# A different order of VectorE's work in the second half of a unit: a two-layer graph attention kernel on one Trainium2 core

## The chip, the core and the metric

The kernel runs on one core of a Trainium2 chip. Its time is the device time of one launch in microseconds (us). A measurement of this kernel is a median of several launches. The profile is of one other launch, taken with the hardware profiler, and has a time of its own.

## What is computed

The input is 64 graphs of S = 128 nodes with H = 384 features (x) and an adjacency matrix each (adj). Two layers run one after the other on every graph, and then a residual layer normalisation closes:

```python
for l in range(2):
    m_left  = h @ W_left[l].T;  m_right = h @ W_right[l].T
    u_left  = h @ m_left.T / sqrt(H);  u_right = h @ m_right.T / sqrt(H)
    u = u_left * triu(adj) + u_right * swap(triu(adj, 1))
    e = exp(u) * adj
    attention = e / (sum(e, 2) + 1e-10)
    ctx = attention @ (h @ W_lin[l].T + b_lin[l])
    h = relu(layer_norm(ctx, ln_a[l], ln_b[l]))   # std with ddof=1, eps 1e-3 on it
out = layernorm(x + h)                            # eps 1e-5 on the variance
```

## The kernel before

**Tiling.** Four graphs form a group (G = 4; an index q or a half p = q // 2 names them), and 16 groups are worked through as 8 pairs. A *unit* is one layer of one group; a pair has four units, u = 0 and 1 (layer 0 of its two groups) and u = 2 and 3 (layer 1 of them). All four compute engines run the same sequence of `step(pair, u, ...)`, each with the order of its own instructions written out by hand; semaphores tie them together. An engine executes strictly in that order, so an instruction that waits holds up everything behind it.

**What one step holds.** The step of unit k does the matrix products of unit k ("this"), the softmax, context and layer normalisation of unit k-1 ("before"), and for u = 0 and 1 also the residual and the last normalisation of a group whose layer 1 ended one unit earlier ("before2"). It also prepares the transposed features of unit k+1 ("after"). TensorE's products are made from float32 numbers split in a high and a low part, three products each (L287 to L289), so that every tile that TensorE reads is first split: ScalarE writes the high part, VectorE or GpSimd the low one.

**TensorE's order in a step.** `values(0..2)` (ps_v), `projection(0)` (ps_n), `context(0)` (ps_c), `values(3)`, contexts 1 to 3 alternating with projections 1 to 3, projections 4 and 5, then `scores` (ps_u) for chunks 0 and 1 of q = 0 and 2, the three groups of `transposes` for the next unit (L381; of x_in in u = 0 and 3), the scores with chunk 2, the adjacency's transposes (L391, u = 0 and 3 only), and the last scores. The scores with chunk 2 wait for all six low parts of n (`need(pe, dve_nlo, 6 * k + 2 * chunks[-1] + 2)`); `values(2)` waits for the first value tile of the unit to be read out of PSUM (dve_vb, L660).

**ScalarE's order in the second half.** n_high(3), normalize(2), n_high(4), normalize(3), n_high(5), then the high parts of h. The two normalizes (L510) wait for `shift`, which VectorE writes in `layernorm_scalars` (L687 den2, L691 gain, L693 shift); so n_high(4) and n_high(5) (L503) stand behind `shift` too.

**GpSimd's order there.** `power_rstd` (L936), `power_std` (L942), in u = 0 and 1 two mask products (L1000, 128x512 each), then in u = 0 and 3 `affine(2)` and `affine(3)`, each a product (L950) and a sum (L952), which wait for ScalarE's normalizes. In the next step it begins with times_adj(0) (L916), which waits for ScalarE's exponent, and that for VectorE's `masked(0)`.

**VectorE.** Its pieces in the second half: `n_low(3..5)` (L666), `final_apply(0..3)` (L745, y_out, u = 0 and 1), `centre(0)`, `centre(1)` (L709) and `affine(0)`, `affine(1)` (L717), the centring and affine of layer 1 for two of the four graphs (u = 0 and 3), `normalize(0)`, `normalize(1)` (L699, u = 1 and 2), the scalars, and `h_split(0..2)` (L762, L766: low parts of the next unit's features, which wait for ScalarE's high parts). The next step then begins with `masked(0)` (L646, L652), `v_bias(0)` (L660, vb), `masked(1)`, `v_bias(1)`, and in u = 0 and 1 `residual(0)` (L729), which reads what `affine(0)` wrote. SyncE stores y_out once all four final_apply are done; the next final_apply(0) waits for that store.

Of the kernel before, what the change touches and what calls it, by code (L numbers as in the profile page):

```python
# [14 lines left out]
def gnn_resnorm_kernel(nc, x, adj, w_left, w_right, w_lin, b_lin, ln_a, ln_b, out):  # L15
# [15 lines left out]
    G = 4  # L31
# [12 lines left out]
    with ExitStack() as ctx:  # L44
# [131 lines left out]
        def need(eng, s, n):  # L176

            if not isinstance(n, int) or n > 0:
                eng.wait_ge(s, n)
# [440 lines left out]
        def _(dve):  # L620
# [12 lines left out]
            def step(pair, u, this, after, before, before2):  # L633
# [5 lines left out]
                i = 2 * pair + (0 if u == 3 else -1)  # L639
# [23 lines left out]
                def n_low(o):  # L663
                    ch, side = divmod(o, 2)
                    need(dve, act_nhi, 6 * k + o + 1)
                    nc.vector.tensor_tensor(n_lo[:, ch, :, side, :],  # L666
                                            ps_n[o % 2][:, :].rearrange("p (q i) -> p q i", q=G),
                                            n_hi[:, ch, :, side, :].bitcast(F32),
                                            ALU.subtract).then_inc(dve_nlo, 1)
# [5 lines left out]
                def aggregate():  # L675
                    need(dve, dve_bn, 4 * k)
                    need(dve, dve_den2, k - 1)

                    nc.vector.tensor_scalar(den[:, :], c_sb[pb][:, :, H], 1e-10, 1e-3, ALU.add, ALU.mult)\
                        .then_inc(dve_den, 1)  # L680
                    for q in range(G):
                        nc.vector.bn_aggr(mv[:, q, :], bn[:, q, :]).then_inc(dve_mv, 1)  # L682
# [13 lines left out]
                def normalize(q):  # L696

                    c = c_sb[pb][:, q, 0:H]
                    nc.vector.tensor_scalar(c, c, mv[:, q, 0:1], gain[:, q:q + 1],  # L699
                                            ALU.subtract, ALU.mult).then_inc(dve_norm, 1)  # L700

                def centre(q):

                    if q == 0:
                        need(dve, dve_mv, 4 * k)
                        if isinstance(pair, int) and k == 3:
                            dve.wait_ge(d_small, 16 * 4)
                    c = c_sb[pb][:, q, 0:H]
                    nc.vector.scalar_tensor_tensor(c, c, mv[:, q, 0:1], a1_bc[:, :],  # L709
                                                   ALU.subtract, ALU.mult).then_inc(dve_za, 1)  # L710

                def affine(q, group):


                    c = c_sb[group % 2 if isinstance(group, int) else pb][:, q, 0:H]
                    need(dve, dve_za, 2 * group + q + 1)
                    nc.vector.scalar_tensor_tensor(c, c, gain[:, q:q + 1], b1_bc[:, :],  # L717
                                                   ALU.mult, ALU.add).then_inc(dve_z, 1)
# [22 lines left out]
                def final_apply(q):  # L741
                    if q == 0:
                        need(dve, pool_rstd, j + 1)
                        need(dve, d_out, 16 * (j + 1))
                    nc.vector.tensor_scalar(y_out[:, q, :], c_sb[hb][:, q, 0:H], fmv[:, q, 0:1],  # L745
                                            rstd[:, q:q + 1], ALU.subtract, ALU.mult)\
                        .then_inc(dve_out, 1)
# [4 lines left out]
                def h_split(c):  # L752

                    src = t_bank[c][:, :] if u in (0, 3) else h_full[:, c, :]
                    src = src.rearrange("p (q i) -> p q i", q=G)
                    hi = hT_hi[pb][:, c, :, :]
                    n = 2 * pair + u - 1
                    if u in (0, 3):
                        need(dve, act_thi, high_parts + c + 1)
                    elif c < 2:  # L760
                        need(dve, act_h, 3 * n + c + 1)
                        nc.vector.tensor_copy(hi, src).then_inc(dve_thi, 1)  # L762
                        need(dve, dve_thi, 2 * n + c + 1)
                    else:
                        need(dve, act_thi, high_parts + 1)
                    nc.vector.tensor_tensor(hT_lo[pb][:, c, :, :], src, hi.bitcast(F32),  # L766
                                            ALU.subtract).then_inc(dve_tlo, 1)
# [93 lines left out]
                if before:  # L861
                    stats(3)
                    aggregate()
                if before2:
                    final_apply(0)
                if this:
                    n_low(3)
                if before and u in (0, 3):
                    centre(0)
                    centre(1)  # L870
                if before:
                    layernorm_scalars()
                if before and u in (1, 2):
                    normalize(0)
                    normalize(1)
                if before and u in (0, 3):
                    affine(0, i)
                    affine(1, i)
                if before2:
                    final_apply(1)  # L880
                if this:
                    n_low(4)
                if before2:
                    final_apply(2)
                if this:
                    n_low(5)
                if before2:
                    final_apply(3)
                if first_unit:
                    wlin_lo_parts(1)  # L890
                    w_lo_part(1, 0, c_sb[1][:, 0:KC, 0:H])
# [1 line left out]
                if after:  # L893
                    for c in range(KC):
                        h_split(c)

            nc.vector.memset(half[:, :], 0.5)
            nc.vector.memset(mhalf[:, :], -0.5)

            for i in range(2):  # L900
                nc.vector.memset(v_hi[i][:, :, H:HV].bitcast(F32), 1.0)
                last = nc.vector.memset(v_lo[i][:, :, H:HV].bitcast(F32), 0.0)
            last.then_inc(dve_const, 1)
            run(dve, step)

        @block.gpsimd
# [141 lines left out]
```

## Time and profile before

| | us |
|---|---|
| median of 3 launches (903.75 to 905.79) | 903.84 |
| time of the profiled launch | 907.64 |
| its span, first to last instruction | 905.9 |
| TensorE matmuls busy | 864.2 |
| VectorE busy | 623.1 |
| ScalarE busy | 403.2 |
| GpSimd busy | 384.9 |

Times within the trace are us from the start of the span. "PE" is TensorE, "DVE" VectorE, "ACT" ScalarE, "POOL" GpSimd. A timeline row gives start, duration, engine, line of the code, operation, the tile written and the tiles read, and how many like it were merged (x2). What stands in brackets is how long the engine was idle before it and what ended that. The duration of a VectorE instruction reaches some hundredths past the start of the one behind it, so the pace of a chain is read from start to start.

### The profile page before, as it was taken

Reading aid. Unit: us, or ns where it says so; the run is one execution under the profiler, and the core shown is the slowest. Engines: PE = TensorE matmul, PEld = TensorE weight load, DVE = VectorE, ACT = ScalarE, POOL = GpSimd, SP = SyncE. Lnnn points to the kernel's source line nnn. Section 1 sums busy time; section 2 is a strip of 40 time slices with the busy share of each in tenths; the row PEclk is TensorE's granted clock in tenths of the full one; section 3 lists DMA queues with packets and bytes.
Section 4 is the critical chain, followed back from the end, with each engine's and each line's share of the span. In section 5 each row is a group of like instructions: output and inputs, shape, how many; then the busy total and the mean of one; then the engine's idle time right before and its main releaser. Section 6 shows DMA issues by size and latency. Waiting matters only on the chain.

```text
span 905.9 us, 13618 instructions
## 1 busy us (share of the span) xinstructions
PE 864.2 (95%) x4898; PEld 787.9 (87%) x4898; DVE 623.1 (69%) x1344; ACT 403.2 (45%) x780; POOL 384.9 (42%) x409
## 2 busy tenths in 40 slices
PE   8999999999999999999999999999999999999990
PEld 7899998999989998899988999899998999989880
DVE  3565578765786568765788557785578765777567
ACT  3545444544345444454444444345444544344440
POOL 1323356414554336533544335533456414554234
PEclk9999999999999999999999999999999999999995
DMA  9200012300032011210123001230012300100001
GB/s 318 83 13 1 1 36 82 116 1 23 21 115 76 1 36 60 93 47 1 36 82 105 13 1 35 82 117 1 1 36 82 117 2 1 36 36 35 2 0 69
DMA packets 36449, 45.56 MB, mean 50 GB/s; under 512 B 1952, under 2 KB 36256, under 8 KB 36384
## 3 DMA queue, kind: packets, MB, share of 16 engines
q1 hardware_dynamic: 36384, 44.70, 14.7%
q8 instruction: 39, 0.64, 0.3%
q14 instruction: 26, 0.21, 0.1%
HBM read 32.12 MB, written 12.58 MB: 49 GB/s over the span
## 4 chain that ended last, share of the span: by engine, by line
PE 88%; DVE 8%; issue 1%; ACT 1%; DMA 1%; POOL 0%; POOLq 0%; DVEq 0%
PE ps_n L287 13%; PE ps_n L288 13%; PE ps_n L289 13%; PE ps_v L287 7%; PE ps_v L289 7%; PE ps_v L288 7%; PE ps_u L287 5%; PE ps_u L289 5%; PE ps_u L288 5%; PE ps_c L289 2%; PE ps_c L288 2%; PE ps_c L287 2%; DVE c_sb L709 2%; DVE y_out L745 1%; DVE c_sb L717 1%
## 5 line engine op out<-in xcount | busy, mean ns | idle before, releaser
L666 DVE TENSOR_TENSOR n_lo<-ps_n,n_hi 128x512 fp32r<-128x512 f32 x192 | 132.6, 691 | 145.9 <-ACT n_hi L503 144.7
L929 POOL TENSOR_TENSOR v_lo<-vb,v_hi 128x384 fp32r<-128x384 f32 x128 | 134.9, 1055 | 119.4 <-ACT v_hi L491 103.2
L503 ACT ACTIVATE n_hi<-ps_n 128x512 fp32r<-128x512 f32 x192 | 113.9, 593 | 142.3 <-PE ps_n L289 140.6
L916 POOL TENSOR_TENSOR ex<-ex,adjT 128x256 f32<-128x256 f32 x64 | 47.4, 740 | 199.1 <-ACT ex L479 199.1
L287 PE MATMUL ps_v<-wlinT_hi,hT_hi 128*128 128x384 f32 x384 | 129.0, 336 | 0.3 <-DVE wlinT_lo L623 0.3
L289 PE MATMUL ps_v<-wlinT_hi,hT_lo 128*128 128x384 f32 x384 | 128.7, 335 | 0.0
L288 PE MATMUL ps_v<-wlinT_lo,hT_hi 128*128 128x384 f32 x384 | 128.6, 335 | 0.0
L287 PE MATMUL ps_u<-n_hi,hT_hi 128*128 128x256 f32 x384 | 113.6, 296 | 12.2 <-DVE n_lo L666 12.2
L491 ACT ACTIVATE v_hi<-vb 128x384 fp32r<-128x384 f32 x128 | 66.7, 522 | 115.8 <-DVE vb L660 113.3
L660 DVE TENSOR_TENSOR vb<-ps_v,b_bc 128x384 f32<-128x384 f32 x128 | 70.9, 554 | 67.5 <-PE ps_v L289 67.5
L287 PE MATMUL ps_n<-hT_hi,wL_hi 128*128 128x512 f32 x288 | 112.4, 390 | 1.1 <-DVE n_lo L666 1.1
L289 PE MATMUL ps_n<-hT_hi,wL_lo 128*128 128x512 f32 x288 | 113.1, 393 | 0.0
L288 PE MATMUL ps_n<-hT_lo,wL_hi 128*128 128x512 f32 x288 | 112.9, 392 | 0.0
L287 PE MATMUL ps_n<-hT_hi,wR_hi 128*128 128x512 f32 x288 | 112.6, 391 | 0.0
L288 PE MATMUL ps_n<-hT_lo,wR_hi 128*128 128x512 f32 x288 | 112.6, 391 | 0.0
L289 PE MATMUL ps_n<-hT_hi,wR_lo 128*128 128x512 f32 x288 | 112.2, 390 | 0.0
L289 PE MATMUL ps_u<-n_hi,hT_lo 128*128 128x256 f32 x384 | 109.8, 286 | 0.0
L288 PE MATMUL ps_u<-n_lo,hT_hi 128*128 128x256 f32 x384 | 109.6, 285 | 0.0
L673 DVE BATCH_NORM_STATS2 bn<-c_sb 128x6 f32<-128x384 f32 x128 | 70.5, 553 | 29.1 <-ACT c_sb L496 29.1
L287 PEld LDWEIGHTS ps_u<-n_hi,hT_hi 128*128 128x128 f32 x384 | 74.3, 194 | 15.1 <-DVE n_lo L666 13.9
L942 POOL TENSOR_TENSOR std<-mv,half 128x4 f32<-128x4 f32 x32 | 34.3, 1072 | 119.9 <-DVE mv L682 119.9
L510 ACT ACTIVATE c_sb<-c_sb,shift,gain 128x384 f32<-128x384 f32 x64 | 44.9, 704 | 84.0 <-DVE shift L693 84.0
(113 smaller groups left out, 1807.1 us busy)
## 6 DMA issues: line engine op xcount, KB each, us to landing
x_in<-in_x_dram SPq DMA_DIRECT2D x16, 768.0 KB, 6.0
out_dram<-y_out SPq DMA_DIRECT2D x15, 768.0 KB, 3.6
x_res<-in_x_dram SPq DMA_DIRECT2D x14, 768.0 KB, 4.6
adj_in<-in_adj_dram SPq DMA_DIRECT2D x16, 256.0 KB, 2.8
c_sb<-in_L_gnn_W_left_dram SPq DMA_DIRECT2D x2, 576.0 KB, 6.5
y_out<-in_L_gnn_W_right_dram SPq DMA_DIRECT2D x2, 576.0 KB, 7.0
out_dram<-y_out SPq DMA_DIRECT2D x2, 384.0 KB, 2.6
c_sb<-in_L_gnn_W_lin_dram SPq DMA_DIRECT2D x1, 576.0 KB, 5.6
```

The costliest lines, as they stand in the source:

```text
L287: nc.tensor.matmul(dst, s_hi, m_hi, start=first, stop=False)
L288: nc.tensor.matmul(dst, s_hi, m_lo, start=False, stop=False)
L289: return nc.tensor.matmul(dst, s_lo, m_hi, start=False, stop=last)
L491: nc.scalar.activation(v_hi[buf][:, q, 0:H], vb[:, q % 2, :], ACT.Copy)\
L503: nc.scalar.activation(n_hi[:, ch, :, side, :], ps_n[o % 2][:, :].rearrange("p (q i) -> p q i", q=G), ACT.Copy).then_inc(act_nhi, 1)
L510: nc.scalar.activation(c_sb[pb][:, q, 0:H], c_sb[pb][:, q, 0:H], ACT.Identity, bias=shift[:, q:q + 1], scale=gain[:, q:q + 1])\
L660: nc.vector.tensor_tensor(vb[:, q % 2, :], ps_v[q % 2][:, 0:H], b_bc[:, layer if this else 1, :], ALU.add).then_inc(dve_vb, 1)
L666: nc.vector.tensor_tensor(n_lo[:, ch, :, side, :], ps_n[o % 2][:, :].rearrange("p (q i) -> p q i", q=G), n_hi[:, ch, :, side, :].bitcast(F32),
L673: nc.vector.bn_stats(bn[:, q, :], c_sb[pb][:, q, 0:H]).then_inc(dve_bn, 1)
L916: nc.gpsimd.tensor_tensor(ex[:, p], ex[:, p], adjT[pb][:, 2 * p:2 * p + 2, :], ALU.mult)\
L929: nc.gpsimd.tensor_tensor(v_lo[buf][:, q, 0:H], vb[:, q % 2, :], v_hi[buf][:, q, 0:H].bitcast(F32), ALU.subtract)\
L942: nc.gpsimd.tensor_tensor(std[:, :], mv[:, :, 1], half[:, :], ALU.pow)\
```

## The change

Only VectorE's order in the second half of a step changes; no instruction is added or removed, and none changes its operands. The last normalisation's applies no longer stand between the low parts of n: one stays ahead of n_low(5), three go behind the h splits. Layer 1's centring and affine (two graphs, u = 0 and 3) go behind them as well. `layernorm_scalars` now follows n_low(3) directly.

```diff
                     aggregate()
-                if before2:
-                    final_apply(0)
                 if this:
                     n_low(3)
-                if before and u in (0, 3):
-                    centre(0)
-                    centre(1)
                 if before:
                     layernorm_scalars()
                 if before and u in (1, 2):
                     normalize(0)
                     normalize(1)
-                if before and u in (0, 3):
-                    affine(0, i)
-                    affine(1, i)
-                if before2:
-                    final_apply(1)
                 if this:
                     n_low(4)
                 if before2:
-                    final_apply(2)
+                    final_apply(0)
                 if this:
                     n_low(5)
-                if before2:
-                    final_apply(3)
...
                 if after:
                     for c in range(KC):
                         h_split(c)
+                if before2:
+                    for q in range(1, G):
+                        final_apply(q)
+                if before and u in (0, 3):
+                    centre(0)
+                    centre(1)
+                    affine(0, i)
+                    affine(1, i)
```

## Rows read from the trace of the kernel before

**Rows 1.** Page, busy time by engine (us, share of the span, instructions).
```profile
PE 864.2 (95%) x4898; PEld 787.9 (87%) x4898; DVE 623.1 (69%) x1344; ACT 403.2 (45%) x780; POOL 384.9 (42%) x409
```

**Rows 2.** Waits: us in total, times, longest.
```profile
PE ps_u L287 <- DVE n_lo L666: 12.2, 7, 1.8
```

**Rows 3.** Timeline of TensorE, end of a unit u = 3 and start of the next.
```profile
439.57 0.60 PE L381 MATMUL ps_v<-ident,x_in 128*128 128x128 f32 x4
439.93 0.36 PE L287 MATMUL ps_u<-n_hi,hT_hi 128*128 128x256 f32 x1
...
446.44 0.33 PE L287 MATMUL ps_v<-wlinT_hi,hT_hi 128*128 128x384 f32 x1
...
450.09 0.34 PE L287 MATMUL ps_c<-v_hi,e_hi 128*128 128x386 f32 x1
```

**Rows 4.** Timeline of TensorE, the same place in the unit u = 0 behind it.
```profile
466.35 0.60 PE L381 MATMUL ps_v<-ident,x_in 128*128 128x128 f32 x4
468.70 0.39 PE L287 MATMUL ps_u<-n_hi,hT_hi 128*128 128x256 f32 x1 [1.75 <-DVE n_lo L666]
```

**Rows 5.** Timeline of VectorE in that unit u = 0.
```profile
461.40 2.95 DVE L709 SCALAR_TENSOR_TENSOR c_sb<-c_sb,mv,a_bc 128x384 f32<-128x384 f32 x2
...
465.81 1.17 DVE L745 TENSOR_SCALAR y_out<-c_sb,fmv,rstd 128x384 f32<-128x384 f32 x1
...
467.97 0.68 DVE L666 TENSOR_TENSOR n_lo<-ps_n,n_hi 128x512 fp32r<-128x512 f32 x1
468.57 0.47 DVE L745 TENSOR_SCALAR y_out<-c_sb,fmv,rstd 128x384 f32<-128x384 f32 x1
468.96 0.68 DVE L766 TENSOR_TENSOR hT_lo<-ps_t,hT_hi 128x512 fp32r<-128x512 f32 x1
```

**Rows 6.** Timeline of ScalarE in that unit.
```profile
464.87 0.71 ACT L510 ACTIVATE c_sb<-c_sb,shift,gain 128x384 f32<-128x384 f32 x1 [4.11 <-DVE shift L693]
465.49 0.57 ACT L503 ACTIVATE n_hi<-ps_n 128x512 fp32r<-128x512 f32 x1
...
466.56 0.58 ACT L503 ACTIVATE n_hi<-ps_n 128x512 fp32r<-128x512 f32 x1
```

**Rows 7.** Timeline of GpSimd in that unit.
```profile
461.06 1.29 POOL L1000 TENSOR_TENSOR mask<-adjT,side_of 128x512 f32<-128x512 f32 x1
462.32 1.61 POOL L1000 TENSOR_TENSOR mask<-adj_in,side_of 128x512 f32<-128x512 f32 x1
465.66 1.10 POOL L950 TENSOR_TENSOR c_sb<-c_sb,a_bc 128x384 f32<-128x384 f32 x1 [1.73 <-ACT c_sb L510]
466.83 1.00 POOL L952 TENSOR_TENSOR c_sb<-c_sb,b_bc 128x384 f32<-128x384 f32 x1
```

**Rows 8.** Timeline of VectorE in the unit u = 1 that follows.
```profile
490.24 0.96 DVE L687 SCALAR_TENSOR_TENSOR den<-std,den 128x4 f32<-128x4 f32 x1
...
491.45 1.00 DVE L693 SCALAR_TENSOR_TENSOR shift<-mv,gain 128x4 f32<-128x4 f32 x1
```

**Rows 9.** Timeline of GpSimd in that unit u = 1.
```profile
489.89 1.29 POOL L1000 TENSOR_TENSOR mask<-adjT,side_of 128x512 f32<-128x512 f32 x1
491.15 1.28 POOL L1000 TENSOR_TENSOR mask<-adj_in,side_of 128x512 f32<-128x512 f32 x1
```

**Rows 10.** Timeline of VectorE, unit u = 3; then the starts of two units.
```profile
434.62 1.14 DVE L709 SCALAR_TENSOR_TENSOR c_sb<-c_sb,mv,a_bc 128x384 f32<-128x384 f32 x2
...
442.00 0.69 DVE L646 TENSOR_TENSOR um<-ps_u,mask 128x512 f32<-128x512 f32 x1 [0.15 <-PE ps_u L289]
...
445.08 0.56 DVE L660 TENSOR_TENSOR vb<-ps_v,b_bc 128x384 f32<-128x384 f32 x1 [1.93 <-PE ps_v L289]
...
500.28 0.56 DVE L660 TENSOR_TENSOR vb<-ps_v,b_bc 128x384 f32<-128x384 f32 x1 [0.62 <-PE ps_v L289]
```

**Rows 11.** Timeline of GpSimd, end of unit u = 3 and start of the next.
```profile
439.23 0.87 POOL L950 TENSOR_TENSOR c_sb<-c_sb,a_bc 128x384 f32<-128x384 f32 x1
...
447.55 1.06 POOL L922 TENSOR_TENSOR e_lo<-ex,e_hi 128x256 fp32r<-128x256 f32 x1
```

## Prediction

> **What bounds the kernel now.** I read the busy times first: TensorE's matmuls fill 864.2 us of the span, VectorE 623.1 us [rows 1]. TensorE is the bound wherever it is fed, so the question is where it is not. The list of waits has one such place of any weight: TensorE waits 12.2 us in 7 times for a low part of n, at most 1.8 us each [rows 2]. Seven is the number of units u = 0 that have the last normalisation beside layer 1's (pairs 1 to 7).
>
> The timeline of TensorE gives the true loss. Where nothing is late, in u = 3, the scores restart 0.36 us after the start of the last group of transposes; in u = 0 they restart 2.35 us after it [rows 3, 4]. That is 1.99 us per pair (the 1.75 us of the bracket and the pipe filling again), 7 x 1.99 = 13.9 us in all. More than this the change cannot give back by this route.
>
> What is late there is read backwards. TensorE restarts 0.73 us after the start of n_low(5), 467.97 to 468.70 [rows 4, 5]. In front of it stand, on VectorE, the two centrings (2.95 us for a pair that takes 1.14 us in u = 3 [rows 5, 10]), the scalars, two affines, and two applies, one of which took 1.17 us where another took 0.47 [rows 5]. ScalarE's high parts 4 and 5 sit behind `shift` too: it was idle 4.11 us until it came [rows 6]. Both long VectorE times have one explanation in the rows: GpSimd's mask products run from 461.06 to 463.93, while the centrings are at work, and the apply issued at 465.81 ended at 466.98, 0.22 us after the GpSimd product of 465.66 to 466.76 [rows 5, 7]. A VectorE instruction that reads two SBUF tensors, or an apply, stands still until the GpSimd instruction that was there first is through.
>
> **The change, part by part (u = 0, pairs 1 to 7).**
>
> *The scalars move ahead of the centrings.* The scalars now begin where centre(0) began, 461.40 [rows 5]; std is ready by then, since GpSimd started its masks at 461.06, behind it [rows 7]. The model for what follows is u = 1, which has this order already: there den2 begins 0.35 us after the first mask product, as here 0.34 us, is held until that product ends, and shift is held until the second ends: 491.15 + 1.28 = 492.43 against 491.45 + 1.00 = 492.45 [rows 8, 9]. So shift is done 2.21 us after den2's start, at 463.61. It does not come 2.9 us earlier (the centrings' whole price), only 1.2: the masks hold whatever stands there. ScalarE's normalize(2) starts at about 463.65 in place of 464.87, and its high parts move by the same 1.22 us: n_hi(4) ends at 464.84, n_hi(5) at 467.14 - 1.22 = 465.92 [rows 6].
>
> *n_low(4), apply(0), n_low(5).* n_low(4) starts at 464.87 and occupies 0.60 us (467.97 to 468.57 [rows 5]). final_apply(0) would start at 465.48 and, unhindered, take 0.39 us to the next start, which lets n_low(5) go at 465.95, bound by its high part. But GpSimd is early as well: its affine(2) starts 0.79 us after normalize(2)'s start (465.66 against 464.87 [rows 6, 7]), so at 464.44; its product takes 0.87 us with VectorE out of its way [rows 11], and its sum begins 0.07 us later (466.83 against 466.76 [rows 7]), at 465.38: a tenth before the apply. The sum lasts 0.87 to 1.00 us, the apply ends 0.22 us later at 466.47 to 466.60, and n_low(5) starts 0.08 us before that, at about 466.45. TensorE restarts at 467.18; unhindered it would at 466.35 + 0.36 = 466.71. Left of the wait: 0.47 us. The Trainium skill, SBUF — State Buffer, section "Who interferes with whom", has it that the pair of ports which VectorE shares with GpSimd is an exclusive lock, and whoever issues first keeps it for the whole instruction; by that rule the 0.1 us by which GpSimd leads costs the whole 0.47 us, and if the apply led, nothing. The rows above (1.17 against 0.47 us) agree.
>
> *Behind the splits.* From 466.45: n_low(5) and three splits at 0.60 each (2.40), three applies at 0.39 (468.57 to 468.96 [rows 5]; 1.17), two centrings and two affines at 0.53 (half of 1.14 less the overlap [rows 10]; 2.12). masked(0) starts at 472.1. Before, it could start about as soon as its scores were there, as in the unit behind u = 3 (0.15 us of waiting [rows 10]). In this tail GpSimd has nothing left: its affines end near 468.5, and its next work waits for masked(0). Hence the uncontended prices.
>
> What is late next is v_bias(0). masked(0) with its sum takes 1.15 us (442.00 to 443.15, where the wait of 1.93 us before 445.08 begins [rows 10]), v_bias(0) 0.56 us: the value tile is read out at 472.14 + 1.15 + 0.56 = 473.85. TensorE's values(2) wants it 6.51 us after its restart (439.93 to 446.44 [rows 3]), at 473.69. With 0.05 us for the signal (468.65 to 468.70 [rows 4, 5]) that is a new wait of 0.21 us. context(0) is no problem: it comes 10.16 us after the restart, at 477.3; the low part e_lo it needs ended 6.61 us after masked(0)'s start in the unit behind u = 3 (447.55 + 1.06 against 442.00 [rows 3, 10, 11]), so at 478.7 by that; but 1.93 us of those 6.61 were VectorE's wait for the values, which ScalarE and GpSimd sat through as well, so 476.8. The slack is 0.5 us, and TensorE's own 0.2 us adds to it.
>
> *u = 3 (pairs 0 to 6).* n_low(5) was not late. Centrings and affines, 2.12 us, go behind the splits: masked(0) starts at about 441.8 + 2.1 = 443.9, v_bias(0) at 445.05, when its values arrive anyway at 445.08 [rows 10]. Cost 0.
>
> *u = 1 (pairs 1 to 7).* High parts 4 and 5 stay where `shift` puts them. Three applies, 1.17 us, go behind the splits; v_bias(0) had 0.62 us of waiting [rows 10], so it is 0.55 us late, and TensorE's slack at values(2) is 446.44 - 445.64 = 0.80 us [rows 3, 10]. Cost 0; without that slack it would be 0.55 us x 7 = 3.9 us. u = 2, the first pair's u = 0 and the last unit keep their order. The store of y_out leaves 1 to 3 us later; the next final_apply(0) that waits for it comes some 24 us after it. Cost 0.
>
> **Sum.** Per pair 1.99 - 0.47 - 0.21 = 1.31 us, times 7 = 9.2 us. The profiled launch took 907.64 us, 3.8 us (0.42%) above the median shown; its like would be 898.4. From the median, 903.84 - 9.2 = 894.6. Measuring this kernel tells about 0.3% (2.7 us) from no change.
>
> **Rivals.**
> - *The apply goes first (or costs nothing).* The race is 0.1 us wide. Then TensorE restarts at 466.71 with no wait. The splits are bound by ScalarE's high part of h, ready at 466.75, and end at 468.55; masked(0) at 471.84, the tile read at 473.55, values(2) due at 473.22: 0.38 us late. Per pair 1.61, in all 11.3 us: 892.6. Chance 0.25. If the new wait were absent too, 13.9 us: 889.9. Chance 0.07.
> - *The scalars gain nothing.* If den2 and shift were held longer than in u = 1, so that shift stays at 464.83, n_low(5) still waits for a high part that ends at 467.14, plus an apply held by GpSimd's sum. n_low(5) then starts at about 467.6 instead of 467.97, and the new wait at values(2) takes 0.2 of the 0.4 us: about 1 us in all, 902.8, no change. Against it stands u = 1, equal to a hundredth. Chance 0.07.
> - *The seven instructions behind the splits become the path (slower).* They lie ahead of masked(0), whose products feed ScalarE, GpSimd and context(0). At the contended prices (a centring 2.95 / 2 = 1.48 instead of 0.53, an apply 1.08 instead of 0.39 [rows 5]) the tail is 4 x 0.95 + 3 x 0.69 = 5.9 us longer; TensorE would wait 5.9 more per pair in u = 0 alone, and the time be 894.6 + 7 x 5.9 = 936. It decides from 1.31 us more per pair, about a fifth of that. Against it: GpSimd is out of work there. Chance 0.06, for the slow side as a whole.
> - *Half-way*: the new waits (values(2), context(0)) cost 0.5 us more than the 0.21 counted, since the slack at context(0) is thin: 898. Chance 0.13.
>
> **How the numbers follow.** Forecast 0.42 for 894.6 (its own range 893 to 896), the rest as above. The range leaves out the no-change and slower cases and half of the lowest: 890.5 to 898.5. Faster by over 0.3%: 0.42 + 0.25 + 0.07 + 0.13, 0.87; within 0.3%: 0.07; slower 0.06.
>
> **What would show it.** In the profile after: TensorE's wait for n_lo falls from 12.2 us to about 2 or 3, with 7 waits still listed if the apply is held (its duration then near 1.1 us), none if not. `shift` ends 1.2 us earlier in u = 0, and ScalarE's longest wait for it falls to about 2.9. A new TensorE wait at ps_v for vb appears, 7 times 0.2. VectorE's wait of 1.93 before v_bias(0) is gone in the units behind u = 0 and 3. Centrings run at 0.6 us everywhere. The forecast is wrong if masked(0), not n_low(5), turns out to set when TensorE goes on.

## The result, and the profile after

The change makes the kernel faster, by about half of what was forecast. The changed kernel takes 900.16 us (median of 5 launches, 899.35 to 900.56), the kernel before, run beside it, 904.15 us (median of 5, 903.75 to 907.78): ratio 0.9946, 95% interval 0.9932 to 0.9960. Forecast were 894.6 us and a range of 890.5 to 898.5. A second comparison on another occasion (the last experiment below) gave 899.26 us and 0.9943 (0.9926 to 0.9960).

How much TensorE itself won per pair is read from its restarts in u = 0. These are rows of the changed kernel's timeline of TensorE, for two neighbouring pairs, with the two later places that the text comes to:

```profile
357.66 0.39 PE L287 MATMUL ps_u<-n_hi,hT_hi 128*128 128x256 f32 x1 [0.32 <-DVE n_lo L666]
...
464.44 0.60 PE L381 MATMUL ps_v<-ident,x_in 128*128 128x128 f32 x4
465.36 0.39 PE L287 MATMUL ps_u<-n_hi,hT_hi 128*128 128x256 f32 x1 [0.32 <-DVE n_lo L666]
...
471.97 0.44 PE L287 MATMUL ps_v<-wlinT_hi,hT_hi 128*128 128x384 f32 x1
...
473.64 0.39 PE L287 MATMUL ps_n<-hT_hi,wL_hi 128*128 128x512 f32 x1
...
480.96 0.42 PE L287 MATMUL ps_c<-v_hi,e_hi 128*128 128x386 f32 x1 [0.37 <-ACT c_sb L496]
```

The first of these restarts in the kernel before (the second is in [rows 4]), and its projection(0) behind the second:

```profile
360.34 0.39 PE L287 MATMUL ps_u<-n_hi,hT_hi 128*128 128x256 f32 x1 [1.76 <-DVE n_lo L666]
...
476.80 0.39 PE L287 MATMUL ps_n<-hT_hi,wL_hi 128*128 128x512 f32 x1
```

A pair took 468.70 - 360.34 = 108.36 us and now takes 465.36 - 357.66 = 107.70 us: 0.66 us less, 4.6 us over the seven pairs. That agrees with the medians (4.0) and the ratio (4.9). The forecast was 1.31 us per pair. The start after the last transposes is now 0.92 us where it was 2.35 and would be 0.36 without a wait, so 1.43 us of the 1.99 were won there. Something behind it gave 0.77 back. The waits of TensorE in the changed kernel (us in total, times, longest) name what:

```profile
PE ps_c L287 <- ACT c_sb L496: 2.5, 7, 0.4
PE ps_u L287 <- DVE n_lo L666: 2.2, 7, 0.3
PEld ps_v L287 <- DVE vb L660: 1.6, 7, 0.2
```

The second and third lines were forecast, each with its seven times (PEld is TensorE's loading of weights). The first was not: TensorE waits in every pair before context(2), until ScalarE has copied context(1) out of PSUM (L496, `c_copy(1)`). The kernel before has no such line.

The page line of busy time, to compare with [rows 1]:

```profile
PE 864.6 (96%) x4898; PEld 785.4 (87%) x4898; DVE 621.3 (69%) x1344; ACT 403.9 (45%) x780; POOL 376.6 (42%) x409
```

The same work in a shorter span; it does not show the new wait. VectorE in that u = 0 of the changed kernel, and the start of the next unit:

```profile
459.50 0.82 DVE L687 SCALAR_TENSOR_TENSOR den<-std,den 128x4 f32<-128x4 f32 x1
...
460.57 1.00 DVE L693 SCALAR_TENSOR_TENSOR shift<-mv,gain 128x4 f32<-128x4 f32 x1
462.83 0.69 DVE L666 TENSOR_TENSOR n_lo<-ps_n,n_hi 128x512 fp32r<-128x512 f32 x1 [1.26 <-ACT n_hi L503]
463.43 1.27 DVE L745 TENSOR_SCALAR y_out<-c_sb,fmv,rstd 128x384 f32<-128x384 f32 x1
464.63 0.68 DVE L666 TENSOR_TENSOR n_lo<-ps_n,n_hi 128x512 fp32r<-128x512 f32 x1
...
467.02 1.25 DVE L745 TENSOR_SCALAR y_out<-c_sb,fmv,rstd 128x384 f32<-128x384 f32 x3
468.19 1.14 DVE L709 SCALAR_TENSOR_TENSOR c_sb<-c_sb,mv,a_bc 128x384 f32<-128x384 f32 x2
469.25 1.14 DVE L717 SCALAR_TENSOR_TENSOR c_sb<-c_sb,gain,b_bc 128x384 f32<-128x384 f32 x2
470.31 0.68 DVE L646 TENSOR_TENSOR um<-ps_u,mask 128x512 f32<-128x512 f32 x1
...
471.36 0.55 DVE L660 TENSOR_TENSOR vb<-ps_v,b_bc 128x384 f32<-128x384 f32 x1
...
478.04 0.79 DVE L729 SCALAR_TENSOR_TENSOR c_sb<-c_sb,x_res 128x384 f32<-128x384 f32 x1
...
479.33 0.54 DVE L660 TENSOR_TENSOR vb<-ps_v,b_bc 128x384 f32<-128x384 f32 x1
```

GpSimd beside it:

```profile
462.39 1.02 POOL L946 TENSOR_TENSOR c_sb<-c_sb,a_bc 128x384 f32<-128x384 f32 x1 [0.84 <-ACT c_sb L510]
463.49 1.00 POOL L948 TENSOR_TENSOR c_sb<-c_sb,b_bc 128x384 f32<-128x384 f32 x1
```

Up to here the forecast's steps stand. `shift` is held until the second mask product ends and is done 2.07 us after den2's start (forecast 2.21), not earlier. The first apply ends 0.21 us after GpSimd's sum (463.49 + 1.00 against 463.43 + 1.27), with 1.27 us where 0.47 are needed, and n_low(5) is late by it. The order of the two is not the one forecast, though: the apply's row starts at 463.43, 0.06 us ahead of the sum's at 463.49 (0.05 or 0.06 in all seven pairs), and it was held all the same. The tail of seven runs at uncontended prices (1.14 us for a pair against 2.95 in [rows 5]). v_bias(0) costs TensorE 0.18 us at values(2) (forecast 0.21): the first matmul after it comes 6.61 us behind the restart, where the forecast reckoned 6.51, and projection(0), which follows values(2), comes 8.28 us behind it (473.64 - 465.36), where it was 8.10 (476.80 - 468.70).

The miss lies further on. ScalarE in the changed kernel, ahead of context(2):

```profile
475.62 0.42 ACT L484 ACTIVATE e_hi<-ex 128x256 fp32r<-128x256 f32 x1 [1.59 <-POOL ex L912]
...
479.91 0.53 ACT L491 ACTIVATE v_hi<-vb 128x384 fp32r<-128x384 f32 x1 [2.60 <-DVE vb L660]
480.34 0.47 ACT L496 ACTIVATE c_sb<-ps_c 128x386 f32<-128x386 f32 x1
```

and in the kernel before, with context(2) on TensorE in the last line:

```profile
482.42 0.53 ACT L491 ACTIVATE v_hi<-vb 128x384 fp32r<-128x384 f32 x1 [2.30 <-DVE vb L660]
482.85 0.47 ACT L496 ACTIVATE c_sb<-ps_c 128x386 f32<-128x386 f32 x1
...
483.60 0.34 PE L287 MATMUL ps_c<-v_hi,e_hi 128*128 128x386 f32 x1
```

ScalarE makes `v_high(3)` ahead of `c_copy(1)`, and v_high(3) waits for v_bias(3) on VectorE. Before, the copy ended at 483.32 and context(2) began at 483.60, with 0.15 us for the signal (480.81 to 480.96 in the changed kernel): a slack of 0.13 us. Counted from TensorE's restart, v_bias(3) now starts 13.97 us after it (479.33 - 465.36) instead of 13.15 (481.85 in the kernel before, 468.70): 0.82 us late against a slack of 0.13, and of that TensorE's own delay at values(2) covers 0.18. The rest, about 0.5 us, is the new wait. How the lateness travels is in the chain that ended last (start, duration, what):

```profile
474.85 0.74 POOL ex L912
...
475.94 0.51 ACT v_hi L491
476.45 0.49 ACT n_hi L503
...
476.96 0.69 DVE n_lo L666
477.66 0.47 DVE bn L673
478.12 0.71 DVE c_sb L729
...
479.33 0.55 DVE vb L660
```

From the late masked(0) and masked(1) it goes to GpSimd's products, over ScalarE's e_high(1) and v_high(2) to n_high(0), back to VectorE's n_low(0), and there through stats(0) (L673) and residual(2), which meets GpSimd and takes 0.79 us (0.54 in the kernel before), to v_bias(3). Of the 0.82 us, 0.58 are there when n_low(0) starts (11.60 us after the restart, 11.02 before), and 0.25 come from the longer residual(2).

### The profile page after: what moved, and what is told of

Read it like the earlier page. It is cut to its first block, busy times and chain, and to the rows that moved or that the text cites. A ratio compares the mean times of both kernels' runs of the same rounds, so it can differ in the third digit from the quotient of the medians.

```text
span 898.1 us, 13618 instructions
## 1 busy us (share of the span) xinstructions
PE 864.6 (96%) x4898; PEld 785.4 (87%) x4898; DVE 621.3 (69%) x1344; ACT 403.9 (45%) x780; POOL 376.6 (42%) x409
## 4 chain that ended last, share of the span: by engine, by line
PE 78%; DVE 12%; issue 4%; ACT 3%; POOL 3%; POOLq 0%; DVEq 0%; ACTq 0%
PE ps_n L287 12%; PE ps_n L288 12%; PE ps_n L289 12%; PE ps_v L287 6%; PE ps_v L289 6%; PE ps_v L288 6%; PE ps_u L289 4%; PE ps_u L288 4%; PE ps_u L287 4%; PE ps_c L287 2%; PE ps_c L289 2%; PE ps_c L288 2%; DVE y_out L745 2%; DVE hT_lo L766 2%; ACT n_hi L503 1%
## 5 line engine op out<-in xcount | busy, mean ns | idle before, releaser
L673 DVE BATCH_NORM_STATS2 bn<-c_sb 128x6 f32<-128x384 f32 x128 | 70.5, 553 | 29.1 <-ACT c_sb L496 29.1
L938 POOL TENSOR_TENSOR std<-mv,half 128x4 f32<-128x4 f32 x32 | 32.3, 1008 | 119.5 <-DVE mv L682 119.5
L287 PEld LDWEIGHTS ps_v<-wlinT_hi,hT_hi 128*128 128x128 f32 x384 | 72.3, 188 | 2.8 <-DVE vb L660 1.6
```

The costliest lines, as they stand in the source:

```text
L287: nc.tensor.matmul(dst, s_hi, m_hi, start=first, stop=False)
L673: nc.vector.bn_stats(bn[:, q, :], c_sb[pb][:, q, 0:H]).then_inc(dve_bn, 1)
L938: nc.gpsimd.tensor_tensor(std[:, :], mv[:, :, 1], half[:, :], ALU.pow)\
```

## The experiments

All times are medians of 4 to 6 launches; each ratio is to the kernel before, run beside it. The restart is TensorE's first score with chunk 2 in u = 0. Losses per pair are read from TensorE's timeline against the pace of its own matmuls. The diffs of e1 and e2 are against the kernel before, the others against the changed kernel; `...` marks lines left out.

**e1: the applies alone.**

```diff
                     aggregate()
-                if before2:
-                    final_apply(0)
...
-                if before2:
-                    final_apply(1)
                 if this:
                     n_low(4)
                 if before2:
-                    final_apply(2)
+                    final_apply(0)
                 if this:
                     n_low(5)
-                if before2:
-                    final_apply(3)
...
+                if before2:
+                    for q in range(1, G):
+                        final_apply(q)
```

> Only the applies are moved; centring, affine and scalars keep their old place. Theory T (each TensorE wait is set by the nearest VectorE event: n_low(5), then masked(0) and the chain behind it): n_low(5) starts about 0.8 us earlier than in the kernel before, bound by ScalarE's high part, so the wait for n_lo loses 1.2 us per pair instead of 2.0; the tail behind the splits is three applies (1.2 us), too short to delay values(2) or context(2). The third wait of the changed kernel (context(2) for ScalarE's copy) is absent. Gain 0.8 us x 7 = 5.6 us: about 898.3. Rival R (the wait at context(2) comes from a backlog of VectorE that any apply behind the splits brings): the wait at context(2) is there, 0.3 to 0.5 us, and the gain is 2 to 3 us.

Measured 897.70 us, 0.9916 (0.9898 to 0.9933): faster than the whole change by 2.5 us (by the pace of the pairs in the traces, 107.43 us against 107.70, by 1.9). The only TensorE wait of the three is that for n_lo:

```profile
PE ps_u L287 <- DVE n_lo L666: 5.7, 7, 0.8
```

Nearly half of the old waiting for n_lo is left (5.7 of 12.2 us, [rows 2]), and yet it is the better kernel: a tail of three applies costs nothing later.

**e2: scalars, centring and affine alone.**

```diff
-                if before and u in (0, 3):
-                    centre(0)
-                    centre(1)
                 if before:
                     layernorm_scalars()
...
-                if before and u in (0, 3):
-                    affine(0, i)
-                    affine(1, i)
...
                         h_split(c)
+                if before and u in (0, 3):
+                    centre(0)
+                    centre(1)
+                    affine(0, i)
+                    affine(1, i)
```

> Only the scalars, centring and affine are moved; the applies keep their old place. T: shift comes 1.2 us earlier as in the changed kernel, n_low(5) is held by one apply as there (TensorE loses about 0.5 us), and the tail is 2.1 us instead of 3.3, so masked(0) comes about 0.8 us earlier: the waits at values(2) and context(2) go or nearly go. Loss per pair 0.5 to 0.7 instead of 2.0, gain 9 to 10 us: 894 to 895. R: the wait at context(2) stays at about 0.5 us and the gain is 6 us or less.

Measured 895.62 us, 0.9891 (0.9873 to 0.9909). The waits at values(2) and for c_copy(1) are gone from TensorE's list, that for n_lo stays (3.4 us, 7 times). Each part alone gains more than both together: what they share is the room ahead of masked(0), which three or four instructions fit into and seven do not.

**e3: the tail cut short.**

```diff
                     for q in range(1, G):
-                        final_apply(q)
+                        final_apply(q, 8)
                 if before and u in (0, 3):
-                    centre(0)
-                    centre(1)
-                    affine(0, i)
-                    affine(1, i)
+                    centre(0, 8)
+                    centre(1, 8)
+                    affine(0, i, 8)
+                    affine(1, i, 8)
```

The three functions take the number of columns here, so 376 of 384 columns of these instructions are left out and the output is wrong: the run tells only what the length of the tail costs. It is cut in u = 1 and u = 3 too.

> The changed kernel with the three applies, two centrings and two affines behind the splits cut to 8 of their 384 columns (the other columns are left out of the computation; a memset of one quarter of y_out is added at the start). T: with the tail gone, the waits at values(2) and context(2) vanish, the wait for n_lo stays as it is (0.56 us per pair): loss per pair 0.56, gain against the kernel before 10 us, 894. R: the wait at context(2) stays; gain 6 to 7 us.

Measured 894.32 us, 0.9879 (0.9861 to 0.9896). Both later waits vanish, the one for n_lo is as in the changed kernel (2.3 us, 7 times). So the tail's length is the cause of both, worth 5.8 us against the changed kernel by the medians and 5.3 by the traces (a pair takes 106.95 us for 107.70).

**e4: no apply between the low parts.** `final_apply(0)` moves from ahead of n_low(5) to the head of the tail.

```diff
                 if this:
                     n_low(4)
-                if before2:
-                    final_apply(0)
                 if this:
                     n_low(5)
...
-                    for q in range(1, G):
+                    for q in range(G):
                         final_apply(q)
```

> The changed kernel with final_apply(0) behind the splits too. T: the apply held by GpSimd's sum was all that kept n_low(5), so the wait for n_lo vanishes and TensorE restarts 0.5 us earlier; but masked(0) starts at the same time as in the changed kernel, since the apply is only moved behind the splits. So what is won at the scores is lost at values(2) (0.6 to 0.8 us there instead of 0.17), and the time is that of the changed kernel, 900 within 1 us. A rival that takes the first wait as a loss of its own gives 0.5 x 7 = 3.5 us less: 896.5.

Measured 901.56 us, 0.9958 (0.9944 to 0.9972): 1.4 us slower than the changed kernel, a little outside the 1 us expected. The wait for n_lo is gone, and the one at values(2) has grown, with the place and size expected (the first matmul behind it comes 0.67 us late each time):

```profile
PE ps_v L287 <- DVE vb L660: 3.5, 7, 0.5
PE ps_c L287 <- ACT c_sb L496: 2.4, 7, 0.4
```

A wait that was removed at the scores came back two stages later. Four applies behind the splits also cost 0.23 us at values(2) in the unit behind u = 1 (26.58 us from restart to restart for 26.35). That is the whole of the difference: u = 0 loses 1.34 us here and 1.33 in the changed kernel, and 7 x 0.23 = 1.6 us.

**e5: the work where VectorE was idle.** This is meant to beat both.

```diff
                     aggregate()
+                if before2:
+                    for q in range(1):
+                        final_apply(q)
                 if this:
                     n_low(3)
                 if before:
                     layernorm_scalars()
+                if before and u in (0, 3):
+                    centre(0)
+                    centre(1)
...
                 if this:
                     n_low(4)
-                if before2:
-                    final_apply(0)
-                if this:
                     n_low(5)
...
                     for q in range(1, G):
                         final_apply(q)
                 if before and u in (0, 3):
-                    centre(0)
-                    centre(1)
                     affine(0, i)
                     affine(1, i)
```

> The scalars stay ahead of the centrings, but work goes where VectorE was idle: final_apply(0) back ahead of n_low(3) (0.57 to 0.94 us idle there), both centrings directly behind the scalars (1.26 us idle there in the changed kernel), nothing between n_low(4) and n_low(5); behind the splits three applies and two affines, 2.2 us instead of 3.3. Theory T (TensorE loses only what n_low(5), v_bias(0) and the chain from masked(0) to context(2) are late): n_low(5) is then bound by ScalarE's high part, no wait for n_lo; masked(0) starts about 4.0 us after TensorE's restart, under the 4.16 us which cost nothing with only the centring moved. No loss, 13 to 14 us faster than the kernel before: 890 to 891, the fastest so far. Rival: it is the total of VectorE's work between n_low(3) and context(2) that counts, not its place; then it ends at 894 to 896.

Measured 891.03 us, 0.9842 (0.9824 to 0.9859). All three waits are gone: TensorE restarts 0.36 us after the last transposes, the pace it keeps in [rows 3].

```profile
460.41 0.60 PE L381 MATMUL ps_v<-ident,x_in 128*128 128x128 f32 x4
460.77 0.38 PE L287 MATMUL ps_u<-n_hi,hT_hi 128*128 128x256 f32 x1
```

VectorE there: apply(0) at its short price, the centrings in what was idle time, masked(0) 4.06 us after the restart (4.95 in the changed kernel).

```profile
453.84 0.45 DVE L745 TENSOR_SCALAR y_out<-c_sb,fmv,rstd 128x384 f32<-128x384 f32 x1
...
457.61 1.14 DVE L709 SCALAR_TENSOR_TENSOR c_sb<-c_sb,mv,a_bc 128x384 f32<-128x384 f32 x2
...
464.83 0.68 DVE L646 TENSOR_TENSOR um<-ps_u,mask 128x512 f32<-128x512 f32 x1
```

The rival, that only the total of VectorE's work from n_low(3) on counts, expected 894 to 896 and falls: one apply has left that stretch, but both centrings are still in it, and they cost nothing where VectorE was idle.

**e6: a second apply early.** As e5, with `for q in range(2): final_apply(q)` ahead of n_low(3) and the other two in the tail.

> As the run before, with final_apply(1) ahead of n_low(3) too; the tail is 1.8 us. T: nothing left to gain, the same time within 0.5 us, unless final_apply(1) meets GpSimd's power (1.0 us) and holds n_low(3) by 0.3 us, which the scalars, held by the mask products in any case, do not pass on. Rival: 2 us less than the run before, if a shorter tail still pays.

Measured 890.62 us, 0.9838 (0.9821 to 0.9856): the same as e5. Nothing is left to gain on this route.

**e7: the centrings and affines one stage later.**

```diff
                 if this:
                     v_bias(1)
+                if before2:
+                    centre(0, hb, k - 1)
+                    centre(1, hb, k - 1)
+                    affine(0, j, hb)
+                    affine(1, j, hb)
...
-                if before and u in (0, 3):
-                    centre(0)
-                    centre(1)
-                    affine(0, i)
-                    affine(1, i)
```

`centre` and `affine` are given the tiles of the unit before here.

> The changed kernel with the two centrings and two affines moved on, behind v_bias(1) of the next unit. masked(0) then starts 2.1 us earlier, so this tells whether the wait at context(2) hangs on masked(0) or on when VectorE comes to v_bias(3). If on masked(0): the waits at values(2) and context(2) both vanish, and only that for n_lo is left: 894. If on v_bias(3) (its value tile has to be read, then ScalarE works v_high(3) before c_copy(1), and context(2) waits for that copy): VectorE idles over 1 us before v_bias(0) and has the 2.1 us still to do before n_low(0), so v_bias(3) comes 0.9 us later than in the changed kernel; values(2) does not wait, context(2) waits 1.3 to 1.5 us: about 5 us slower than the changed kernel, 905.

Measured 948.43 us, 1.0470 (1.0442 to 1.0497). The expectation had the direction, and neither the place nor the size. The long waits, 2.4 us each, are before context(1), one place ahead of the expected one; only five of the 19, of 0.4 us, are before context(2):

```profile
PE ps_c L287 <- ACT c_sb L496: 36.2, 19, 2.4
```

TensorE goes straight from values(3) into such a wait, so the product behind it is context(1). The last two lines are ScalarE beside it:

```profile
501.42 0.34 PE L289 MATMUL ps_v<-wlinT_hi,hT_lo 128*128 128x384 f32 x1
504.19 0.59 PE L287 MATMUL ps_c<-v_hi,e_hi 128*128 128x386 f32 x1 [2.44 <-ACT c_sb L496]
...
502.65 0.52 ACT L491 ACTIVATE v_hi<-vb 128x384 fp32r<-128x384 f32 x1 [3.21 <-DVE vb L660]
...
503.56 0.48 ACT L496 ACTIVATE c_sb<-ps_c 128x386 f32<-128x386 f32 x1
```

It is the same chain one graph earlier. The moved work stands ahead of v_bias(2); ScalarE makes v_high(2) from that, and n_high(0), ahead of c_copy(0); and context(1) waits for this copy. Three things had been left out of the expected size: the work comes late behind u = 3 as well as behind u = 0, so there are 14 long waits; four instructions that cost 2.1 us in the tail take 4.0 us (496.51 to 500.48) where GpSimd is at work; and TensorE then runs at half clock for a stretch after most of them (below). VectorE there:

```profile
494.48 0.56 DVE L660 TENSOR_TENSOR vb<-ps_v,b_bc 128x384 f32<-128x384 f32 x1 [1.21 <-PE ps_v L289]
...
496.51 1.89 DVE L709 SCALAR_TENSOR_TENSOR c_sb<-c_sb,mv,a_bc 128x384 f32<-128x384 f32 x2
498.32 2.23 DVE L717 SCALAR_TENSOR_TENSOR c_sb<-c_sb,gain,b_bc 128x384 f32<-128x384 f32 x2
500.48 1.09 DVE L729 SCALAR_TENSOR_TENSOR c_sb<-c_sb,x_res 128x384 f32<-128x384 f32 x1
```

masked(0) came early here (VectorE stood idle for 1.21 us behind it, until the values came), and the waits for a copy were there all the same. So such a wait needs no late masked(0): any work that VectorE has to do before a v_bias brings it. That context(2) of the changed kernel hangs on v_bias(3) is tested by e9, not by this run.

**e8: the one apply before n_low(4).** `final_apply(0)` moves up by one place, from between n_low(4) and n_low(5) to ahead of n_low(4).

> The changed kernel with final_apply(0) ahead of n_low(4), not behind it: there VectorE is idle 1.26 us and GpSimd has not begun its affines. T with the port theory: the apply takes 0.47 us instead of 1.27, n_low(5) is bound by ScalarE's high part, no wait for n_lo, and the splits end 0.4 us earlier. TensorE is 0.56 us earlier at its restart and VectorE only 0.4 us earlier at masked(0), so the later waits grow by 0.15 us and the gain is 0.4 us per pair: 897.3. If the apply's length has nothing to do with GpSimd it stays at 1.27 us here and n_low(4) is not hindered: 900.

Measured 897.52 us, 0.9913 (0.9894 to 0.9933). The wait for n_lo is gone (TensorE restarts 0.36 us after the last transposes), and the apply is back at 0.47 us, so its 1.27 us were GpSimd's doing:

```profile
459.58 0.47 DVE L745 TENSOR_SCALAR y_out<-c_sb,fmv,rstd 128x384 f32<-128x384 f32 x1
```

**e9 and e10: one swap on ScalarE.** e9 is the changed kernel with c_copy(1) ahead of v_high(3); e10 is the changed kernel beside it.

```diff
+                if before:
+                    c_copy(1)
                 if this:
                     v_high(3)
                 for q in range(1, G):
-                    if before:
+                    if before and q > 1:
                         c_copy(q)
```

> The changed kernel with one swap on ScalarE: c_copy(1) stands ahead of v_high(3), no longer behind it, so that it does not wait for v_bias(3). If context(2) waits because VectorE comes late to v_bias(3) and ScalarE's order passes that on, the wait at context(2) vanishes and those for n_lo (0.3 by its bracket) and values(2) stay: 0.5 us per pair less, 3.7 us faster than the changed kernel, about 896.5. If context(2) waits for something else (its own e_lo, or PSUM), the wait stays under another name and the time is 900.

> The changed kernel once more, beside the kernel with the swap on the same chip: 900 within 1 us, all three waits of TensorE as in its first profile.

Measured 896.12 us, 0.9903 (0.9888 to 0.9918), and 899.26 us, 0.9943 (0.9926 to 0.9960): 3.1 us apart, 3.7 expected. The traces have 0.58 us per pair (107.12 us against 107.70), 4.1 us in all, and e9's profiled launch lost 0.9 us more than e10's ahead of its first restart. The line for context(2) is gone from e9's list; the other two are what they were. VectorE is as late at v_bias(3) as in the changed kernel (13.97 us after the restart), and it costs nothing, since the copy no longer stands behind it.

## Why the prediction was wrong

Point by point, per pair:

- *1.99 us are lost at the scores in u = 0, and no more can be won by this route*: right. e5 and e6 win 14.4 and 14.8 us by launches, somewhat more than the 13.9 for a reason given in the last section, and their TensorE shows no loss at these places.
- *`shift` comes 1.2 us earlier, held by the mask products*: right, from the neighbouring unit's rows. It ends 2.87 us ahead of the last transposes (461.57 to 464.44), where it ended 1.52 ahead (464.83 to 466.35).
- *The first apply is held by GpSimd's sum, 0.47 us of the wait stay*: right. Measured 0.56, and e8 shows GpSimd as the cause. The forecast saw a race of 0.1 us here, with no wait if the apply led. By the rows the apply did start first, by 0.06 us, and was held; GpSimd's start times are rough, so who really led stays open. Of the rule of the Trainium skill cited there (SBUF — State Buffer, "Who interferes with whom") the traces bear out that the VectorE instruction stands still until the other is through, 1.27 us against 0.47, and in e7 1.89 and 2.23 us for pairs that take 1.14 alone; that whoever issues first wins, these rows do not show.
- *The tail at uncontended prices, v_bias(0) late, a new wait of 0.21 us at values(2)*: right, measured 0.18 us.
- *What is late next*: this step failed. The prediction followed masked(0) to v_bias(0) and to context(0), found 0.5 us of slack there and stopped. It never asked about v_bias(3) and context(2), where the kernel before had 0.13 us. The lateness of 0.8 us went past context(0), through ScalarE's and GpSimd's queues back to VectorE, and stopped TensorE there for 0.53 us more. e9 puts that place at 3.1 us in all by launches (4.1 by traces), e3 both later waits at 5.8 us (5.3 by traces). With this term the sum is 1.99 - 0.56 - 0.18 - 0.53 = 0.72; the three products of context(2) take 0.08 us longer behind their wait (0.61 us against 0.53), which leaves 0.64, where the traces give 0.66, and 7 x 0.66 = 4.6 us.
- *Half-way rival* (0.13 by its chance): it named context(0) as thin and 898 as its time. The mechanism is near and the place is wrong. Its price, 0.5 us per pair above the 0.21 counted, is about what was measured (0.77 in all against 0.21). With the first wait at 0.56 and not 0.47 the time by these terms is 894.6 + 3.9 + 0.6 = 899.1 us; measured were 900.16 and, in the repeat, 899.26.
- *u = 1 and u = 3 cost nothing*: right for the changed kernel.

## What to carry to other kernels

A queue that is only reordered moves its slack too: before a block of work is put ahead of something, take the slack of every later instruction that another engine waits for, up to the point where the engine next idles, not of the first one alone. The idle brackets of the engine that gets the work show where it fits at no cost: here the changed kernel takes 9 us more than e5, which has the same instructions with three of them in the gaps ahead of n_low(3) and behind the scalars. Look also at what else uses SBUF at the new place, since the same instruction took 0.5 or 1.3 us.

## What the runs showed of the hardware

TensorE's clock fell after waits in the middle of the kernel. In the profiled launch of the kernel before, it restarted at 577.07 after a wait of 1.75 us, and some 1.4 us later fell to half clock (1.2 GHz of its 2.4) for about 3.4 us, then ran at full clock again (1.00 from 582.5 on). The granted clock of the two stretches below, 0.86 and 0.59, gives these times. The columns are the stretch, its length, each engine's busy time with its instructions, the granted clock, and DMA:

```profile
577.00:579.10 2.10, 2.03 (x14) 2.03 (x15) 2.10 (x5) 0.00 (x0) 1.05 (x2) 0.86 0.36 133
579.10:582.50 3.40, 3.40 (x19) 3.40 (x18) 1.22 (x3) 0.90 (x2) 0.73 (x1) 0.59 0.42 152
```

It happened after two of that launch's seven waits. The two units took 28.41 and 28.38 us from restart to restart where the others took 26.85, which is 3.1 of the 3.8 us by which this launch is longer than the median shown. In the changed kernel's profile, with waits of 0.4 us at most in the pairs, it does not occur (granted 1.00 from 110 to 842), nor in e1's with waits of 0.8 us. In e7, with waits of 2.4 us, it came nine times. What decides after which wait it comes, these runs do not show.

The clock also moves the time that the ratios are taken to. In the launches of the kernel before that ran beside the experiments, the mean granted clock was 0.987 or 0.988 at times of 903.7 to 905.7 us, 0.986 at 906.1 to 906.7, and 0.983 at 907.8. Its median was 905.0 to 906.1 there and 903.84 at first, so the ratios of the experiments hold 1 to 2 us beyond the waits that their changes removed; in part this is the lower clock after long waits, which the kernels without such waits do not have.
